# A two-layer graph kernel on Trainium2: relation rows by one-hot products, and an add moved from VectorE to Pool

## The edit

In layer 0 the relation row of each edge is now a product: VectorE compares the edge's type, as a byte broadcast to all partitions, with the numbers 0 to 127 and 128 to 255 of the partitions, which gives two one-hot matrices of 128x512 a group, and TensorE multiplies them with the 200x128 table held in SBUF. `e_h` first holds the source rows, gathered straight to their place: those of the first 24 tiles already in the dense stage, those of the others in layer 0, up to ten groups ahead. VectorE adds the product (in PSUM) to them, and ScalarE then writes the product over them for layer 1. In the dense stage Pool gathers no relation rows, and it makes the add of the input rows to `h2`, which VectorE made before, in a step of its own; all that comes behind is one step later. The type indices are no longer turned into columns.

```diff
@@ -25,8 +25,8 @@
-SEG, FROM_PREV, TO_NEXT = range(3)
-KINDS = 3
+TYPE, SEG, FROM_PREV, TO_NEXT = range(4)
+KINDS = 4
@@ -76,6 +76,9 @@
+    RELS = L0_gnn_rel_embed.shape[0]
+    assert P < RELS <= min(2 * P, BYTE)
+    EARLY = 6
@@ -164,8 +167,10 @@
-        idx = sb("idx", [P, 6, T], I32)
-        SRC, DST, AT_END, H_SRC, X_SRC, TYPE = range(6)
+        idx = sb("idx", [P, 5, T], I32)
+        SRC, DST, AT_END, H_SRC, X_SRC = range(5)
+        rel = sb("rel", [P, 2, D])
+        rel_id = sb("rel_id", [P, 2])
@@ -261,6 +266,8 @@
+                    e.iota(rel_i[:], pattern=[[P, 2]], base=0, channel_multiplier=1).then_inc(filled, 1)
+                    e.memset(rel[:], 0.0).then_inc(filled, 1)
@@ -295,11 +302,13 @@
                         e.dma_start(t[:], a).then_inc(weights_in, 16)
+                    e.dma_start(rel[:, 0, :], L0_gnn_rel_embed[0:P, :]).then_inc(weights_in, 16)
+                    e.dma_start(rel[0:RELS - P, 1, :], L0_gnn_rel_embed[P:RELS, :]).then_inc(weights_in, 16)
                     e.wait_ge(src_ready, 1)
...
                     e.dma_start(edge_rows, rows[:].rearrange("q k i -> q (k i)")).then_inc(rows_out, 16)
-                    e.wait_ge(weights_in, 6 * 16)
+                    e.wait_ge(weights_in, 8 * 16)
                     e.wait_ge(rows_out, 32)
@@ -366,7 +375,8 @@
-                    e.tensor_copy(type_f[:], type_i[:])
+                    e.tensor_copy(rows[:, TYPE, :], type_i[:])
+                    e.tensor_copy(rel_id[:], rel_i[:])
@@ -532,16 +542,24 @@
                 def _(e):
-                    for m in range(NG):
+                    for n in range(STEPS):
+                        if at_step(n, A + 5):
+                            g = n - A - 5
+                            row = x_in[:, g % XN, :, :].rearrange("p a d -> p (a d)")
+                            e.wait_ge(h2_ready, g + 1)
+                            e.tensor_tensor(row, h2[:, g % 2, :], row, ALU.add).then_inc(sum_ready, 1)
+                        if n >= NG:
+                            continue
+                        m = n
                         wait(e, dst_stored[m % PN], 16 * (m // PN))
...
                                 .then_inc(gathered[m % PN], 16)
-                        for t in (2 * m, 2 * m + 1):
-                            e.indirect_dma_start(out=e_h[:, t, :], out_offset=None, in_=L0_gnn_rel_embed,
-                                                 in_offset=bass.IndirectOffsetOnAxis(ap=idx[:, TYPE, t:t + 1], axis=0))\
-                                .then_inc(types_in, 16)
+                        if m < EARLY * GT:
+                            e.indirect_dma_start(out=x_src[:, m, :], out_offset=None, in_=x,
+                                                 in_offset=bass.IndirectOffsetOnAxis(ap=idx[:, SRC, m:m + 1], axis=0))\
+                                .then_inc(early_in, 16)
 
@@ -552,8 +570,8 @@
                             e.dma_start(rows(h1_table, g).rearrange("(p a) d -> p (a d)", a=GT), h1_rows[:, g % 3, :]).then_inc(h1_stored[g % 3], 16)
-                        if at_step(n, A + 9):
-                            g = n - A - 9
+                        if at_step(n, A + 10):
+                            g = n - A - 10
                             if g == NG - 1:
@@ -703,39 +721,34 @@
-                        if at_step(n, A + 7):
+                        if at_step(n, A + 8):
-                        if at_step(n, A + 7):
+                        if at_step(n, A + 8):
...
-                        if at_step(n, A + 4):
-                            g = n - A - 4
-                            e.wait_ge(h2_ready, g + 1)
-                            e.tensor_tensor(x_in[:, g % XN, :, :].rearrange("p a d -> p (a d)"), h2[:, g % 2, :],
-                                            x_in[:, g % XN, :, :].rearrange("p a d -> p (a d)"), ALU.add).then_inc(sum_ready, 1)
-                        if at_step(n, A + 5):
-                            g = n - A - 5
+                        if at_step(n, A + 6):
+                            g = n - A - 6
...
-                        if at_step(n, A + 7):
-                            g = n - A - 7
+                        if at_step(n, A + 8):
+                            g = n - A - 8
...
@@ -782,9 +795,12 @@
+            FIRST = SEG if l else TYPE
+            AHEAD = HN if l else 10
...
-                rows = sb("rows", [P, RN, 2, 2 * W], U8, c)
-                h_src = sb("h_src", [P, HN, GT, D], F32, c)
+                rows = sb("rows", [P, RN, 2, (FROM_PREV + 1 - FIRST) * W], U8, c)
+                h_src = sb("h_src", [P, HN, GT, D], F32, c) if l else None
+                onehot = None if l else sb("onehot", [P, 2, 2, GROUP], F32, c)
@@ -801,6 +817,10 @@
+                p_rel = None if l else [ps(f"p_rel{s}", c) for s in range(2)]
+                onehot_ready = None if l else sem("onehot_ready", c)
+                rel_prod = None if l else sem("rel_prod", c)
+                rel_ready = None if l else sem("rel_ready", c)
@@ -850,7 +869,9 @@
                             wait(e, mate_ready, g - RN + 1)
-                            e.dma_start(rows[:, g % RN, :, :], edge_row(g, SEG, FROM_PREV + 1)).then_inc(rows_in[g % RN], 16)
+                            if l == 0:
+                                wait(e, onehot_ready, g - RN + 1)
+                            e.dma_start(rows[:, g % RN, :, :], edge_row(g, FIRST, FROM_PREV + 1)).then_inc(rows_in[g % RN], 16)
                             wait(e, own_turned, g - HN + 1)
@@ -867,12 +888,22 @@
+                    if l == 0:
+                        for g in range(EARLY, GE):
+                            k = g - EARLY
+                            if k >= AHEAD:
+                                e.wait_ge(msg_ready, g - AHEAD + 1)
+                            for t in range(g * GT, (g + 1) * GT):
+                                e.indirect_dma_start(out=e_h[:, t, :], out_offset=None, in_=x,
+                                                     in_offset=bass.IndirectOffsetOnAxis(ap=idx[:, SRC, t:t + 1], axis=0))\
+                                    .then_inc(gathered[k % AHEAD], 16)
+                        return
...
-                        wait(e, src_used, g - HN + 1)
+                        wait(e, acc_prod, g - HN + 1)
...
-                            e.indirect_dma_start(out=h_src[:, g % HN, j, :], out_offset=None, in_=(x, h1_table)[l],
-                                                 in_offset=bass.IndirectOffsetOnAxis(ap=idx[:, (SRC, H_SRC)[l], t:t + 1], axis=0))\
+                            e.indirect_dma_start(out=h_src[:, g % HN, j, :], out_offset=None, in_=h1_table,
+                                                 in_offset=bass.IndirectOffsetOnAxis(ap=idx[:, H_SRC, t:t + 1], axis=0))\
@@ -911,6 +942,16 @@
+                        if l == 0 and at_step(n, A):
+                            g = n - A
+                            e.wait_ge(onehot_ready, g + 1)
+                            wait(e, rel_ready, g - 1)
+                            for j in range(GT):
+                                at = slice(j * P, (j + 1) * P)
+                                for half in range(2):
+                                    mm = e.matmul(p_rel[g % 2][:, at], onehot[:, g % 2, half, at], rel[:, half, :],
+                                                  start=(half == 0), stop=(half == 1))
+                            mm.then_inc(rel_prod, 1)
@@ -920,6 +961,12 @@
+                        if l == 0 and at_step(n, A + 1):
+                            g = n - A - 1
+                            e.wait_ge(rel_prod, g + 1)
+                            e.wait_ge(msg_ready, g + 1)
+                            e.activation(e_h[:, g * GT:(g + 1) * GT, :].rearrange("p j d -> p (j d)"), p_rel[g % 2][:], ACT.Copy)\
+                                .then_inc(rel_ready, 1)
@@ -941,8 +988,16 @@
-                        e.wait_ge(types_in, 16 * T)
-                    for n in range(STEPS):
+                        e.wait_ge(early_in, 16 * EARLY * GT)
+                    for n in range(STEPS):
+                        if l == 0 and at_step(n, A):
+                            g = n - A
+                            e.wait_ge(rows_in[g % RN], 16 * (g // RN + 1))
+                            wait(e, rel_prod, g - 1)
+                            for half in range(2):
+                                ins = e.tensor_scalar(onehot[:, g % 2, half, :].rearrange("p (q i) -> p q i", q=2),
+                                                      rows[:, g % RN, :, 0:W], rel_id[:, half:half + 1], None, ALU.is_equal)
+                            ins.then_inc(onehot_ready, 1)
@@ -950,11 +1005,13 @@
-                            e.wait_ge(gathered[g % HN], gathered.after(g % HN, GT * (g // HN + 1)))
+                            e.wait_ge(rel_prod, g + 1)
+                            if g >= EARLY:
+                                k = g - EARLY
```

(37 more changed lines are left out.)

## What the kernel has to compute

```python
def _layer(h, e_h, src, dst, iso_mask, norm, W_r, W_sl, W_el):
    self_msg = jnp.where(iso_mask[:, None], h @ W_el, h @ W_sl)
    msg = (e_h + h[src]) @ W_r
    agg = jax.ops.segment_sum(msg, dst, num_segments=h.shape[0])
    return rrelu(agg * norm + self_msg)

e_h = rel_embed[rel_id]              # rel_embed is 200 x 128
h = ent_embed                        # = x, 50,000 x 128
for W_r, W_sl, W_el in [(W_r1, W_sl1, W_el1), (W_r2, W_sl2, W_el2)]:
    h = _layer(h, e_h, src, dst, iso_mask, norm, W_r, W_sl, W_el)
...
x = _layernorm(x + _L0_gnn_ref(x, rel_embed, deg_isqrt, src, dst, edge_type_200, ...))
x = _layernorm(x + _L1_gnn_ref(x, edge_index, ...))   # attention over the edges, then an FFN
```

## Baseline

| | |
|---|---|
| time, median of 3 runs | 2668.84 us (2665.56 to 2669.47) |
| span of the profiled execution | 2664.4 us |
| TensorE busy | 2108.4 us, 79% |
| VectorE busy | 1957.4 us, 73% |
| ScalarE busy | 1283.9 us, 48% |
| Pool busy | 1426.5 us, 54% |
| dense stage, first to last indirect gather | 44.8 to 544.1 us |
| layer 0, first to last indirect gather | 564.4 to 813.5 us |
| layer 1, first to last indirect gather | 831.3 to 1091.3 us |

### One profiled run, no edit

The page is one execution under the profiler, slowest core; times in us unless marked ns, Lnnn a source line. Parts: engine busy times, 40 slices in busy tenths (PEclk is TensorE's granted clock), DMA queues, the critical chain, the costliest instruction groups (busy, mean ns, idle before and its releaser), DMA issues. The chain is left out here.

```text
span 2664.4 us, 47955 instructions
## 1 busy us (share of the span) xinstructions
PE 2108.4 (79%) x13630; PEld 1693.7 (64%) x13630; DVE 1957.4 (73%) x7853; ACT 1283.9 (48%) x3019; POOL 1426.5 (54%) x1595
## 2 busy tenths in 40 slices
PE   3777777747776777669999607888299999999998
PEld 3555555537776777657777505666177777777776
DVE  4888888866665777878888685676377777777774
ACT  2788888842211444546565310000156666666665
POOL 2777777757775776275553004777533333333332
PEclk9899998878888999979999758999599999999999
DMA  3788888866666999744443005565313333333331
GB/s 90 218 247 243 240 241 238 239 191 181 180 177 186 298 292 290 231 137 128 124 122 108 30 0 152 177 194 188 148 60 108 108 103 109 105 106 107 106 105 51
DMA packets 378875, 423.36 MB, mean 159 GB/s; under 512 B 54686, under 2 KB 263274, under 8 KB 378614
## 3 DMA queue, kind: packets, MB, share of 16 engines
q1 hardware_dynamic: 334774, 337.16, 40.6%
q0 software_dynamic: 40768, 82.23, 11.8%
q10 hardware_dynamic: 3072, 0.92, 0.2%
HBM read 273.64 MB, written 179.87 MB: 170 GB/s over the span
## 5 line engine op out<-in xcount | busy, mean ns | idle before, releaser
L1670 PEld LDWEIGHTS p_y<-w,g_T 128*128 128x128 f32 x3136 | 365.4, 192 | 46.4 <-issue 24.2
L1670 PE MATMUL p_y<-w,g_T 128*128 128x128 f32 x3136 | 365.8, 275 | 0.0
L1653 POOL TENSOR_TENSOR rstd<-var,minus_half 128x4 f32<-128x4 f32 x98 | 113.5, 1159 | 450.3 <-ACT res L1701 450.2
L1663 PE MATMUL p_f<-nT,w 128*128 128x512 f32 x784 | 354.3, 595 | 0.0
L1688 ACT ACTIVATE nT<-p_n 128x512 f32<-128x512 f32 x98 | 58.5, 597 | 577.0 <-PE p_n L1678 577.0
L1695 ACT ACTIVATE g_T<-p_f,bf 128x512 f32<-128x512 f32 x392 | 267.1, 681 | 31.4 <-PE p_f L1663 31.3
L1083 POOL DMA_INDIRECT x_src<-x_rows,idx x196 | 185.1, 944 | 166.2 <-DVE normed L1250 73.6
L1488 POOL DMA_INDIRECT x_rows<-xv,idx x196 | 210.5, 1074 | 86.2 <-issue 53.1
L538 POOL DMA_INDIRECT x_dst<-in_x_dram,idx x196 | 197.1, 1005 | 100.5 <-issue 100.5
L874 POOL DMA_INDIRECT h_src<-h_table,idx x196 | 190.1, 970 | 87.7 <-issue 55.2
L1663 PEld LDWEIGHTS p_f<-nT,w 128*128 128x128 f32 x784 | 142.0, 191 | 141.7 <-issue 141.7
(11 more groups left out here) (298 smaller groups left out, 5683.5 us busy)
## 6 DMA issues: line engine op xcount, KB each, us to landing
xs<-x_rows SPq DMA_DIRECT2D x98, 512.0 KB, 3.6
x_in<-in_x_dram SPq DMA_DIRECT2D x98, 256.0 KB, 3.6
h_table<-h_rows SPq DMA_DIRECT2D x98, 256.0 KB, 3.9
x_rows<-x_in SPq DMA_DIRECT2D x98, 256.0 KB, 4.4
out_dram<-res SPq DMA_DIRECT2D x98, 256.0 KB, 2.1
x_rows<-x_rows SPq DMA_DIRECT2D x50, 500.0 KB
rows<-edge_rows SPq DMA_DIRECT2D x147, 128.0 KB, 4.5
edge_x<-x_dst SPq DMA_DIRECT2D x98, 128.0 KB, 2.2
```

The lines of the kernel that those rows point to most:

```text
L1663: e.matmul(p_f[ch][:], w_1[:, ch * P:(ch + 1) * P], nT[:, g % 2, :], start=True, stop=True).then_inc(f_prod, 1)
L1670: mm = e.matmul(p_y[g % 2][:, a * D:(a + 1) * D], g_T[:, g % 2, ch, a * P:(a + 1) * P], w_2[:, ch, :], start=(ch == 0), stop=(ch == FCH - 1))
```

## On the chip

Run time went down by 2.2%.

The changed kernel takes 2610.53 us (median of 4, 2607.99 to 2612.28) against 2669.15 us before in the same session. The ratio is 0.9784, 95% interval 0.9772 to 0.9796: 58.6 us less. The profiled execution spans 2609.1 us.

What follows compares the result with a forecast made beforehand. Pool's gathers were taken to pace the kernel in the dense stage and layer 0. From 2669 us, -38 for the dense stage and +15 for layer 0, the rest unchanged, gave 2646 us, between 2612 and 2673.

Steps and rivals of the forecast that it cites:

- a loss of 15 us: Layer 0: 5.5 us a group for 49 groups costs +20 us, less about 5 at the stage's start: +15 us.
- -38 us with ScalarE as the next limit: Dense stage: Pool falls to about 4.0 us a step, below ScalarE's 4.29; 4.55 with waits; 43 us go, less 4.5.
- TensorE's time in layer 0: Layer 0: 16 more recorded instructions a group add 1.9 to 2.2 us; TensorE needs 5.4 to 6.1 and becomes the limit.
- VectorE's comparisons: Layer 0: two comparisons a group, estimated at 0.75 us each, bring VectorE to 4.9 us a group.
- The early source rows: Dense stage: a third gather keeps the first 24 steps near 5.1 us; layer 0's start: about 5 us less.
- The strongest way to slower: Pool's add over 2 us, dense stage gains only 8; TensorE 6.1 us a group in layer 0, +45: 2706 us.

## Afterwards

### Why the prediction was wrong, and where it was right

The forecast was 2646 us, 23 us less; the change gave 2610.5 us, 58.6 us less. The direction was right, and so was what bounded the kernel before. Layer 0 was wrong in sign: a loss of 15 us was booked, and with the gaps at its two ends it gained 16. That is 31 of the 35.5 us of the miss.

**The main cause of the gain: Pool's gathers paced the dense stage, and two of four a step are gone.** The prediction named Pool's four gathers of 1.28 us a step as the pace and gave -38 us with ScalarE as the next limit; the stage became 41.7 us shorter. The mechanism was right, and that the sum came so near is partly luck. From the 18th step on the stage takes 4.47 us a step (4.55 was forecast), with ScalarE 96% busy, and wins 52.3 us; the first steps give back 10.6 us of it, mostly by a wait that the prediction didn't see. With the add put back on VectorE and the rest of the change kept, the kernel took 2601.5 us, all of the gain and 9 us more. With the add moved to Pool and the relation gathers kept it took 2782.0 us. So the gain comes from replacing the gathers, and the moved add costs, as the change orders it.

**The step that failed: TensorE's time in layer 0, put too high.** The prediction kept the 3.87 us of busy time a group that the layer showed for its 28 recorded product instructions, 0.139 us each, and added 16 at 0.117 to 0.139. From this it took 5.5 us a group and booked +20 us. (The lower end of its 5.4 to 6.1 us does not come out of its own numbers: 3.87 and 1.9 make 5.8.) Measured, all 44 take 4.81 us, 0.109 each, and layer 0 became 11.3 us shorter. The larger part of the error is the old work: at 0.109 the 28 take 3.05 us instead of 3.87, and the 16 new ones 1.74 instead of 1.9 to 2.2.

**VectorE's comparisons** were put at 0.75 us each, 0.51 was measured. It changed nothing, since VectorE was not the limit (86% busy in layer 0).

**The early source rows.** These are the rows of the first 24 edge tiles, which Pool gathers already in the dense stage. The prediction counted them as a small gain at the start of layer 0 and let them cost 0.55 us a step in 24 steps. They do shorten layer 0, from 5.07 to 4.81 us a group, since 196 gathers paced it and 172 leave TensorE as the limit. But in the dense stage they lengthen the steps to 4.91 us and lie ahead of Pool's first add. With none of them the kernel took 2609.9 us, the same: 18.7 us won in the dense stage, 12.3 lost in layer 0, 1.6 at its start, and the rest within what the unchanged stages vary by from trace to trace.

**A wait that the prediction didn't see.** Pool works in order. Its first add comes in its tenth step, behind 27 gathers, 34 us, while VectorE has only two buffers for `h2`, one input of that add. VectorE stood still for 14.4 us. It didn't show in the sum because the later steps were faster than forecast. With the early gathers issued after the last destination gather instead, the longest wait for Pool at the start was 4.0 us and the kernel took 2601.6 us, as fast as with the add on VectorE.

**The strongest way to slower** was an add of over 2 us on Pool beside VectorE. The add takes 1.27 us, within the 1.1 to 1.6 us that were estimated, and it was VectorE that paid: its `shift`, an operation on four numbers a partition, waited for the end of Pool's add, 607 instead of 145 ns. Moved behind the add, it took 156 ns and the kernel 2596.3 us, 14 us less. With all of Pool's gathers of the dense stage later as well it took 2582.8 us, and with one row in every second group moved from ScalarE to VectorE 2577.0 us, 33.6 us below the changed kernel. That is below the 2601.5 us with the add on VectorE; but the later gathers and the moved row were not tried with the add there, so it isn't shown that the best kernel needs the move.

What stays open is the early gathers' best place. At the end of the dense stage they delay layer 0; spread through it, each cost the steps 0.74 us (2581.5 us, against 2577.0).

### What to carry to other kernels

Busy time per instruction, from a stage in which TensorE waits at a granted clock below 1.00, is no price for more products: take the pitch from a stretch without pauses, 0.109 us here, and set it against the pace of the engine that bounds the stage. When work goes to an in-order queue, count what stands ahead of its first instruction, and try the parts of a change one by one: here the replacement of the gathers without the move gave 68 us, and the move of the add took 9 back until the work around it was reordered. Work shifted into an earlier stage is not free just because its engine has gaps there: 24 gathers shortened one stage by 12.3 us and lengthened the one before by 18.7.

### What the runs showed of the hardware

- The granted clock of TensorE rose with more work: 0.87 with 1086 instructions in 200 us, 1.00 with 1713 in the same 200 us and the same gathers, with no loss of time (2667.4 against 2667.5 us). In between, 3 us of standstill were followed by 3 us with a mean clock of 0.73.
- A VectorE operation on 128x4 numbers with both inputs in SBUF was held until a Pool add on SBUF had ended (305.07 and 305.09 us). `bn_stats`, with one input, ran beside the same add and kept its median of 275 ns. The Trainium skill (SBUF — State Buffer, "Who interferes with whom") says that a VectorE instruction with two SBUF inputs contends with a GpSimd instruction that reads SBUF, and that the order of issue decides who blocks. This case agrees: the add was issued first and `shift` took 607 ns, against 145 ns without an add on Pool.
- Pool's fp32 add of 128x512 took 1.27 us where VectorE's took 0.68, 1.9 times as long.
- Pool's gathers of 128 rows came 1.25 to 1.28 us apart where Pool waited for no other engine, in the dense stage and in layer 0, so their number on Pool sets a floor: four a group gave 5.05 us in layer 0 before and 5.07 without early rows.
